# Two-layer graph kernel on 8 cores: PE's filling products left out, early and behind the last tile of adj

## The chip, the cores and the metric

The kernel runs on the 8 NeuronCores of one Trainium2 chip, four to a die. Each core computes its own 512 of 4096 nodes' outputs and exchanges nothing with the others. The metric is the device time of the slowest core, in microseconds (us).

Names of engines: PE is TensorE (matrix products; its clock is granted at 1.2 or 2.4 GHz, shown as 0.50 or 1.00), PEld its weight loads, DVE is VectorE, ACT is ScalarE, POOL is GpSimd, SP is SyncE, which here only issues loads.

## What is computed

```python
def reference(x, adj, ...):                       # x 4096x128, adj 4096x4096, f32
    h = jnp.maximum(_layernorm(x), 0.0)
    agg = adj @ h
    msg = relu(agg @ W_msg.T + b_msg)
    x = x + gru_cell(msg, h, W_ih, W_hh, b_ih, b_hh)
    h = jnp.maximum(_layernorm(x), 0.0)
    cos = beta * (h @ h.T) / (norm2 @ norm2.T + EPS)
    P = softmax(cos + (1.0 - adj) * NEG, axis=1)
    x = x + P @ h
```

The aggregation needs all rows of adj on every core, since each core needs layer 2's keys and values of all 4096 nodes for its own 512 queries.

## The kernel before

**Tiling.** Nodes are rotated so that a core's own 512 come first. Rows of adj are worked in nine blocks of 4, 4, 4, 4, 4, 4, 4, 2, 2 tiles of 128 nodes (`BLOCKS`). For each block PE sums 32 products of h0 (normalised x, one weight tile of 128x128 per tile of nodes) with a stretch of adj of 128x512 (128x256 for the two last blocks) into a bank of PSUM (`aggregate`, L998). Pieces of adj are 1 MB loads for two pieces; half of them is used whole, in f32 (L1018), the others are split by ACT and DVE into two f16 parts (three products, L1021 to L1023). An f32 product has two rows in the trace.

**Start.** The core's x comes in three groups, tiles 0 to 3, 4 to 11 and 12 to 31 (`GROUPS`). DVE makes their statistics, ACT the tiles of h0 (L456), and in block 0 PE waits for each tile of h0 (`s_h0`, L1017) and for the pieces of adj. Tiles 0 to 3 use the first load, into the mask ring, tiles 4 to 7 the second, tiles 8 to 31 are loaded into the adj ring.

**Behind a block.** Message and GRU products (L1028), turning of the GRU's output (L987, `turn_gru`), residual, statistics, inverse roots by Newton steps on DVE (L769 to L787), turning of the keys (`keys`), their parts k_hi (ACT L524) and k_lo (DVE L811). Then for each tile t of keys `logits(t)`, 3 products of 128x512 f16 (L1101 to L1103), the mask added on DVE (L843), two exponentials on ACT (L552, L553), the low part p_lo on DVE (L858) and `weigh(t)`, 12 products of 128x128 f16 (L1116 to L1119). For tiles 28 to 31 `weigh` first adds to the denominators, with 128x1 products (L1108), at tile 28 also of the f32 sum of all earlier tiles. DVE's output (L935, L938) follows the last denominators and the last `weigh`.

**Order.** Each engine's order is written by hand in one loop over slots s; a slot is one 128x512 stretch of adj. Tables (`STEP`, `PRE_STEP`, `LAST_STEP`) say how many slots behind a block's end each of its steps stands. Slots 0 to 255 hold the aggregation (`UNITS` is 256), slots 256 to 313 what is left behind the last tile of adj. There are no more products of adj there, and what is left is the chain of the last block and the tiles 25 to 31 of layer 2.

**Filling products.** `keep_busy_early(n)` (L1138) issues n turns of the unit matrix into the bank `OUT`, which nothing uses yet: 72 ahead of slot 0 and 12 ahead of slot 4 (`EARLY_FILL`, `FILL_AFTER`), so behind tiles 0 to 3. `keep_busy_late(n)` (L1143) issues n products of 128x128 f16 of the queries with themselves into unused columns of the denominators' bank, behind a wait for aggT of the last block. `LATE_FILL` places them at slots 256+18, +27, +52 and +65. The loop's last slot is 256+57, so the fourth entry (40 products) is never reached: the program holds 64 + 68 + 40 = 172 of them. No result uses any of it.

Of the kernel before, what the change touches and what calls it, by code (L numbers as in the profile page):

```python
# [60 lines left out]
    "candidate's part": 19, "statistics": 20, "aggregated": 20, "means": 20, "inverse": 27, "inverse's end": 38,  # L61
    "lengths": 39, "values": 39,
}
EARLY_FILL, FILL_AFTER = (72, 12), (4,)
LATE_FILL = ((18, 64), (27, 68), (52, 40), (65, 40))
MASK_LEAD = 1
INVERSE = 12

# [47 lines left out]
def build_program():  # L116
# [868 lines left out]
    def _(pe):  # L985
# [152 lines left out]
        def keep_busy_early(n):  # L1138

            for _ in range(n):  # L1140
                turn(OUT[:, 0:P], ident[:, :])
# [10 lines left out]
        for s in range(LAST + 1):  # L1152
            if s in FILL_AFTER:
                keep_busy_early(EARLY_FILL[1 + FILL_AFTER.index(s)])
            for offset, n in LATE_FILL:
                if s == UNITS + offset:
# [95 lines left out]
```

How the kernel before makes its waits and increments, by code:

```python
    def wait_lo(engine, n):  # L329
        engine.wait_ge(s_lo, split_count(n) + 1)
# [1 line left out]
    def wait_split_buffer(engine, n):  # L333
        i = split_count(n)
        if i >= SPLIT:
            last = max(m for m in range(n) if not whole(m) and split_count(m) == i - SPLIT)
            engine.wait_ge(s_agg, last + 1)
# [1 line left out]
    def wait_piece_used(engine, n):  # L340
        if whole(n):
            engine.wait_ge(s_agg, n + 1)
            if n < NPC:
                engine.wait_ge(s_mx, max(n, 1))
        else:
            wait_lo(engine, n)
# [7 lines left out]
    def wait_piece(engine, n):  # L355
        load = n // 2
        if load < MRING:
            engine.wait_ge(s_mring[load], 16)
        else:
            engine.wait_ge(s_ring[PLACE[load] % RING], 16 * (PLACE[load] // RING + 1))
# [20 lines left out]
    @block.sync  # L382
# [13 lines left out]
        def load_mask(g):  # L396
            sp.wait_ge(s_add, Q * (g - MRING + 1))
            sp.dma_start(masks(g).rearrange("p q c -> p (q c)"), adj_in[g, :, :]).then_inc(s_mring[g % MRING], 16)
# [9 lines left out]
        load_x(2)  # L409
        for place in range(2, MRING + RING):
            load(place)
        sp.dma_start(wT[:, :, :], w_in).then_inc(s_w, 16)
        for s in range(LAST + 1):
            place = s // Q + RING
            if s % Q == Q - 1 and MRING + RING <= place < NLOAD:
                load(place)
            if s in MASK_LOAD:
                load_mask(MASK_LOAD[s])
        sp.wait_ge(s_o, 1)
        sp.dma_start(out, o_sb[:, :, :]).then_inc(s_out, 16)
        sp.wait_ge(s_flag, 1)
        eps_counts = sp.value_load(flag[0:1, 0:1])
```

## Time and profile before

| what | value |
|---|---|
| time, median of 3 runs | 335.9 us (335.51 to 360.55) |
| profiled execution, its own time | 337.04 us |
| its span, slowest core (core 2) | 335.5 us |
| spans of all cores | 331.9 to 335.5 us |
| PE busy, core 2 | 320.6 us (96%), 1759 products |
| DVE busy | 278.7 us (83%) |
| ACT busy | 209.3 us (62%) |
| mean granted clock of PE, core 2 | 0.988 |
| HBM | 227 GB/s over the span |

Busy time is what an engine spent in its instructions. A product's length in the timeline holds its way through the array too, and products overlap: 0.38 us is one of 128x512 f16, while the next begins 0.22 us behind it. The granted clock is written where it changes; ahead of its first change a row shows 1.00. All runs but the one of 360.55 us agree within 0.5%.

### The profile page before, as it was taken

The page shows a single profiled execution, that of the slowest core. Times are in us where ns is not written, and L with a number is a line of the kernel's source. Part 1 is how long each engine was busy: PE and PEld are TensorE (multiplying, and loading weights), DVE is VectorE, ACT ScalarE, POOL GpSimd, SP SyncE. Part 2 cuts the span into 40 slices and gives each one's busy share as a digit, 9 for nine tenths or more (in the row PEclk, how much of TensorE's full clock was granted, in tenths as well). Part 3 has the DMA queues.
Part 4 walks back from the last instruction along what each step waited for, and adds up shares of the span by engine and source line. Part 5 has one row for each costly group of instructions (what it writes and reads, how often), then busy time and mean ns, then how long its engine had stood idle before and what let it go on. Part 6 is the DMA issues. An engine that isn't in the chain of part 4 may idle for free.

```text
span 335.5 us, 6408 instructions; the slowest of 8 cores (331.9 to 335.5 us)
## 1 busy us (share of the span) xinstructions
PE 320.6 (96%) x1759; PEld 183.9 (55%) x1759; DVE 278.7 (83%) x592; ACT 209.3 (62%) x395; POOL 1.2 (0%) x9
## 2 busy tenths in 40 slices
PE   7977999999999999999999999999999999999984
PEld 7733444544445554554455445554455578876863
DVE  2558994977788998899898988898889988888874
ACT  2135816367858775678567856796497767367442
POOL 1000000000000000000000000000000000000000
PEclk9978999999999999999999999999999999999999
DMA  7998697779962899379957997579938992300001
GB/s 190 321 350 300 208 320 246 244 280 292 301 264 65 317 322 301 126 305 287 320 217 259 283 303 284 216 247 306 357 127 292 286 341 92 127 2 2 3 2 35
DMA packets 11125, 76.66 MB, mean 229 GB/s; under 512 B 1488, under 2 KB 1488, under 8 KB 2000
## 3 DMA queue, kind: packets, MB, share of 16 engines
q1 hardware_dynamic: 10800, 76.22, 67.8%
q8 instruction: 16, 0.26, 0.3%
q14 instruction: 21, 0.17, 0.2%
q10 hardware_dynamic: 288, 0.00, 0.0%
HBM read 75.96 MB, written 0.26 MB: 227 GB/s over the span
## 4 chain that ended last, share of the span: by engine, by line
PE 77%; DVE 8%; DMA 6%; issue 5%; ACT 2%; DVEq 1%; SPq 0%; ACTq 0%
PE ps L1018 23%; PE ps L1028 13%; PE ps L1023 9%; PE ps L1021 9%; PE ps L1022 9%; DMA xs<-x_nodes 6%; PE ps L987 4%; PE ps L1101 2%; PE ps L1103 2%; PE ps L1102 2%; PE ps L1116 1%; PE ps L1119 1%; PE ps L1118 1%; DVE stats L618 1%; DVE p L843 1%
## 5 line engine op out<-in xcount | busy, mean ns | idle before, releaser
L658 DVE SCALAR_TENSOR_TENSOR split_lo<-adj_ring,split_hi 128x1024 f16<-128x1024 f32 x76 | 91.0, 1220 | 3.2 <-ACT split_hi L467 3.2
L1018 PE MATMUL ps<-adj_ring,h 128*128 128x512 f32 (+1 forms) x216 | 89.3, 554 | 2.0 <-ACT h L456 2.0
L467 ACT ACTIVATE split_hi<-adj_ring 128x1024 f16<-128x1024 f32 x76 | 75.8, 1044 | 0.0
L1018 PEld LDWEIGHTS ps<-adj_ring,h 128*128 128x128 f32 x216 | 40.7, 193 | 38.6 <-issue 35.5
L1021 PE MATMUL ps<-split_hi,h_hi 128*128 128x512 f16 (+1 forms) x172 | 60.9, 354 | 0.0
L1022 PE MATMUL ps<-split_lo,h_hi 128*128 128x512 f16 (+1 forms) x172 | 60.9, 354 | 0.0
L1023 PE MATMUL ps<-split_hi,h_lo 128*128 128x512 f16 (+1 forms) x172 | 60.9, 354 | 0.0
L552 ACT ACTIVATE p_hi<-p,p_bias 128x512 f16<-128x512 f32 x32 | 22.9, 715 | 21.9 <-DVE p L843 21.8
L1028 PE MATMUL ps<-msgT,wT 128*128 128x512 f32 (+1 forms) x54 | 25.3, 550 | 0.7 <-ACT zT L498 0.5
L1023 PEld LDWEIGHTS ps<-split_hi,h_lo 128*128 128x128 f16 x172 | 16.8, 98 | 16.0
L1022 PEld LDWEIGHTS ps<-split_lo,h_hi 128*128 128x128 f16 x172 | 16.8, 98 | 15.7 <-issue 5.0
L843 DVE SCALAR_TENSOR_TENSOR p<-ps,keys_part_of_logits,mask_ring 128x512 f32<-128x512 f32 x32 | 23.9, 747 | 1.6 <-issue 0.9
L1021 PEld LDWEIGHTS ps<-split_hi,h_hi 128*128 128x128 f16 x172 | 16.8, 98 | 14.1 <-issue 3.6
L1028 PE MATMUL ps<-hT,wT 128*128 128x512 f32 (+1 forms) x54 | 23.6, 545 | 0.0
L1119 PE MATMUL ps<-xs,p_lo 128*128 128x128 f16 x128 | 23.0, 219 | 0.0
L1118 PE MATMUL ps<-xs,p_hi 128*128 128x128 f16 x128 | 23.0, 219 | 0.0
L1116 PE MATMUL ps<-xs,p_hi 128*128 128x128 f16 x128 | 23.0, 219 | 0.0
L553 ACT ACTIVATE p<-p,p_bias 128x512 f32<-128x512 f32 x32 | 22.6, 707 | 0.0
L858 DVE TENSOR_TENSOR p_lo<-p,p_hi 128x512 f16<-128x512 f32 x32 | 22.0, 687 | 0.5 <-ACT p L553 0.5
L502 ACT ACTIVATE nT<-tT,bias 128x512 f32<-128x512 f32 (+1 forms) x9 | 6.1, 675 | 23.7 <-DVE tT L707 23.7
L852 DVE TENSOR_TENSOR p_sum<-p_sum,p 128x512 f32<-128x512 f32 x28 | 19.2, 686 | 0.0
L511 ACT ACTIVATE z<-x_rest,mean_neg 128x128 f32<-128x128 f32 x28 | 9.0, 390 | 15.3 <-DVE mean_neg L760 15.3
(121 smaller groups left out, 441.4 us busy)
## 6 DMA issues: line engine op xcount, KB each, us to landing
adj_ring<-adj_t SPq DMA_DIRECT2D x62, 1024.0 KB, 8.9
mask_ring<-adj_t SPq DMA_DIRECT2D x8, 1024.0 KB, 6.3
xs<-x_nodes SPq DMA_DIRECT2D x1, 1280.0 KB, 18.6
xs<-x_nodes SPq DMA_DIRECT2D x1, 512.0 KB, 10.9
wT<-weights_t SPq DMA_DIRECT2D x1, 448.0 KB, 28.5
xs<-x_nodes SPq DMA_DIRECT2D x1, 256.0 KB, 3.3
out_nodes<-x_rest SPq DMA_DIRECT2D x1, 256.0 KB, 2.5
bias<-biases ACTq DMA_DIRECT2D x1, 3.5 KB, 3.5
```

The source lines that it names most:

```text
L467: nc.scalar.activation(split_hi[:, split_buffer(n), :], piece(n), ACT.Copy, scale=A_SCALE).then_inc(s_hi, 1)
L552: nc.scalar.activation(p_hi[:, t % PB, :], p32[:, t % PB, :], ACT.Exp, bias=p_bias[:, :], scale=NEG)
L658: nc.vector.scalar_tensor_tensor(out=split_lo[:, split_buffer(n), :], in0=piece(n), scalar=A_SCALE, in1=split_hi[:, split_buffer(n), :], o ...
L843: nc.vector.scalar_tensor_tensor(out=p32[:, t % PB, :], in0=LOG[t % 2], scalar=part[:, t:t + 1], in1=masks(g)[:, t % Q, :], op0=ALU.mult, ...
L1018: last = nc.tensor.matmul(sums, lhsT=h0[:, j, :], rhs=piece(n)[:, part], start=j == 0, stop=j == NT - 1)
L1021: nc.tensor.matmul(sums, lhsT=h0_hi[:, j, :], rhs=hi, start=j == 0, stop=False)
L1022: nc.tensor.matmul(sums, lhsT=h0_hi[:, j, :], rhs=lo, start=False, stop=False)
L1023: last = nc.tensor.matmul(sums, lhsT=h0_lo[:, j, :], rhs=hi, start=False, stop=j == NT - 1)
L1028: return nc.tensor.matmul(dst, lhsT=wT[:, w, :], rhs=rhs, start=start, stop=stop, skip_group_check=True)
L1116: nc.tensor.matmul(sums, lhsT=block_cols(hi, r), rhs=vals_hi[:, t, :], start=t == 0 and r == 0, stop=False, skip_group_check=True)
L1118: nc.tensor.matmul(sums, lhsT=block_cols(hi, r), rhs=vals_lo[:, t, :], start=False, stop=False, skip_group_check=True)
L1119: last = nc.tensor.matmul(sums, lhsT=block_cols(lo, r), rhs=vals_hi[:, t, :], start=False, stop=final, skip_group_check=True)
```

## The change

Three constants: both groups of early turns and all late products are left out. The functions stay and are called with 0, or not at all; the wait that each late group had for aggT of the last block goes with it (`weigh` of tile 28 has the same wait at L1128).

```diff
-EARLY_FILL, FILL_AFTER = (72, 12), (4,)
-LATE_FILL = ((18, 64), (27, 68), (52, 40), (65, 40))
+EARLY_FILL, FILL_AFTER = (0, 0), (4,)
+LATE_FILL = ()
```

The orders of DVE, ACT, POOL and SP are the same before and after. Only PE's differs, in four places. At the program's start, on PE (ident is the unit matrix, mask_ring and adj_ring hold adj, h is h0):

```order
 L984 UNCONDITIONAL_BRANCH
-L987 MATMUL ps<-ident 128x128 x72
-L1018 MATMUL ps<-mask_ring,h 128x512 x4
-L987 MATMUL ps<-ident 128x128 x12
-L1018 MATMUL ps<-mask_ring,h 128x512 x4
+L1018 MATMUL ps<-mask_ring,h 128x512 x8
 L1018 MATMUL ps<-adj_ring,h 128x512 x16
 L987 MATMUL ps<-ident,h 128x128 x4
```

PE's first work is now the product of tile 0, and tiles 4 to 7 stand right behind tiles 0 to 3.

Behind the last tile of adj, on PE, between the last GRU product and `logits(29)`:

```order
 L1119 MATMUL ps<-xs,p_lo 128x128
 L1028 MATMUL ps<-msgT,wT 128x256
-L1147 MATMUL ps<-q_hi 128x128 x64
 L1101 MATMUL ps<-q_hi,k_hi 128x512
 L1102 MATMUL ps<-q_lo,k_hi 128x512
```

`logits(29)` stands right behind the last GRU product now. A little later, on PE, between the turning of the last GRU output and `weigh(28)`:

```order
 L1119 MATMUL ps<-xs,p_lo 128x128
 L987 MATMUL ps<-ident,gT 128x128 x2
-L1147 MATMUL ps<-q_hi 128x128 x68
 L1108 MATMUL ps<-ones,p_sum 128x1 x4
 L1108 MATMUL ps<-ones,p_hi 128x1 x4
```

The sums for the denominators follow the turned GRU output directly. The 40 products between `logits(31)` and `weigh(30)` go in the same way.

## Rows read from the trace of the kernel before

**Rows 1.** the page, part 1: busy time, share and instructions of each engine

```profile
PE 320.6 (96%) x1759; PEld 183.9 (55%) x1759; DVE 278.7 (83%) x592; ACT 209.3 (62%) x395; POOL 1.2 (0%) x9
```

**Rows 2.** spans and granted clock of three cores: us, mean clock

```profile
core 2: 335.5 us, clock 0.988
core 3: 332.1 us, clock 0.999
...
core 6: 335.4 us, clock 0.989
```

**Rows 3.** timeline of PE, core 2, first 42 us: start, length, engine, line, operation, [idle before <- releaser]

```profile
1.97 10.35 PE L987 MATMUL ps<-ident 128*128 128x128 f32 x72 [1.97 <-POOL ones L440]
12.16 3.60 PE L1018 MATMUL ps<-mask_ring,h 128*128 128x512 f32 x8
15.60 1.47 PE L987 MATMUL ps<-ident 128*128 128x128 f32 x12
19.04 5.37 PE L1018 MATMUL ps<-mask_ring,h 128*128 128x512 f32 x8 [1.98 <-ACT h L456]
...
30.05 12.23 PE L1018 MATMUL ps<-adj_ring,h 128*128 128x512 f32 x24 [1.95 <-ACT h L456]
```

**Rows 4.** busy us of PE, PEld, DVE, ACT, POOL; PEclk, DMA share, GB/s; core 2

```profile
2.00:4.00 2.00, 2.00 (x10) 2.00 (x11) 0.00 (x0) 1.49 (x2) 0.28 (x1) 1.00 1.01 276
...
8.00:10.00 2.00, 2.00 (x21) 2.00 (x20) 0.00 (x0) 1.58 (x4) 0.00 (x0) 1.00 0.80 258
...
22.00:24.00 2.00, 2.00 (x4) 0.68 (x2) 2.00 (x12) 0.00 (x0) 0.00 (x0) 0.56 1.06 352
```

**Rows 5.** timeline of PE, core 0: the first products

```profile
11.64 3.67 PE L1018 MATMUL ps<-mask_ring,h 128*128 128x512 f32 x8 [0.28 <-DMA mask_ring<-adj_t]
```

**Rows 6.** timeline of PE, core 3: products of block 0

```profile
28.50 10.54 PE L1018 MATMUL ps<-adj_ring,h 128*128 128x512 f32 x24 [1.63 <-ACT h L456]
```

**Rows 7.** timeline of PE, core 6: products of block 0

```profile
21.72 6.68 PE L1018 MATMUL ps<-mask_ring,h 128*128 128x512 f32 x8 [4.36 <-ACT h L456]
28.23 13.90 PE L1018 MATMUL ps<-adj_ring,h 128*128 128x512 f32 x32
```

**Rows 8.** timeline of PE, core 2, behind the last tile of adj

```profile
309.73 3.74 PE L1147 MATMUL ps<-q_hi 128*128 128x128 f16 x64
313.30 0.38 PE L1101 MATMUL ps<-q_hi,k_hi 128*128 128x512 f16 x1
...
316.27 0.41 PE L987 MATMUL ps<-ident,gT 128*128 128x128 f32 x2 [0.82 <-DVE gT L727]
316.52 3.96 PE L1147 MATMUL ps<-q_hi 128*128 128x128 f16 x68
320.45 1.02 PE L1108 MATMUL ps<-ones,p_sum 128*128 128x1 f32 x8
...
322.21 0.39 PE L987 MATMUL ps<-ident,z 128*128 128x128 f32 x2
...
324.30 0.38 PE L1101 MATMUL ps<-q_hi,k_hi 128*128 128x512 f16 x1 [0.84 <-DVE k_lo L811]
...
326.43 2.40 PE L1147 MATMUL ps<-q_hi 128*128 128x128 f16 x40
328.98 0.24 PE L1108 MATMUL ps<-ones,p_hi 128*128 128x1 f16 x4 [0.15 <-DVE p_lo L858]
```

**Rows 9.** timeline of DVE, core 2, behind the last tile of adj

```profile
313.69 0.68 DVE L858 TENSOR_TENSOR p_lo<-p,p_hi 128x512 f16<-128x512 f32 x1
...
316.05 0.75 DVE L843 SCALAR_TENSOR_TENSOR p<-ps,keys_part_of_logits,mask_ring 128x512 f32<-128x512 f32 x1
...
318.96 0.69 DVE L858 TENSOR_TENSOR p_lo<-p,p_hi 128x512 f16<-128x512 f32 x1
...
323.51 0.16 DVE L780 SCALAR_TENSOR_TENSOR ln_y<-ln_t,ln_y 128x4 f32<-128x4 f32 x1
323.62 0.42 DVE L811 SCALAR_TENSOR_TENSOR k_lo<-ps,k_hi 128x256 f16<-128x256 f32 x1
```

## The prediction, on record before the result

> **What bounds the kernel.** I read the page first: PE is busy for 320.6 of 335.5 us [rows 1], so PE is the candidate everywhere, and what has to be found are the stretches where it is not. The list of cores says that cores 2 and 6 are among the slowest and that core 3 is 3.4 us faster, with a granted clock of 0.999 against 0.988 [rows 2]. The timeline of PE over the first 42 us explains that gap. After block 0's products of tiles 12 to 31 begin, core 2 needs until 30.05 + 12.23 = 42.28 for 24 rows (12 tiles) [rows 3]; core 3 until 28.50 + 10.54 = 39.04 for the same [rows 6]; core 6 until 28.23 + 13.90 = 42.13 [rows 7]. Taken from the spans, 293.2, 293.1 and 293.3 us are left. So from that point every core needs 293.2 us, whatever came before: the time is the end of that group on the slowest core, plus 293.2.
>
> That end has two sources. One is arrival: PE waits for h0 at tile 4 until 19.04 us on core 2 and 21.72 on core 6, and at tile 12 until 28.50 on core 3 and 30.05 on core 2 [rows 3, 6, 7]. The other is the clock. The 24 rows take 10.54 us at full clock (0.43 each, core 3) and 12.23 on core 2. PE had been idle from 17.07 to 19.04 there, and the stretch from 22 to 24 us shows 0.56, which is the 1.2 GHz level for 1.76 of its 2 us [rows 3, 4]. Core 6 was idle for 4.36 us and then took 6.68 us for 8 rows that take 3.60 at full clock; the next 32 rows, 13.90 us, are all at full clock [rows 3, 7]. So idle stretches of 2 us and more were followed by the low level here, and it ended again under unbroken work: by 23.8 on core 2, which had resumed at 19.04, and by about 28 on core 6, which had resumed at 21.72. That is 5 to 6.5 us of work, half of it or more at the low level.
>
> Behind the last tile of adj it is different. There the chain runs DVE, ACT, DVE, with PE in small pieces; PE's filling products are 4, 4 and 2.4 us long [rows 8]. Each of them ends before PE is wanted, or its end does no harm, as the next part shows.
>
> **The change, early part.** The 72 turns run from 1.97 to 12.32. Without them PE starts when the first load of adj has landed: core 0 waited for it, past its turns, until 11.64 [rows 5]. That is at the earliest a few us before 12.16, where core 2 began [rows 3]. Nothing is gained by an earlier start, since tile 4 is waited for until 19.04 on core 2 with 1.98 us idle. What can be lost is the clock. The rows of windows show no change of clock at the start (1.00 in both rows), but the count of turns does: 10 in 2 to 4 us, 21 in 8 to 10 us [rows 4]. PE ran the first at half rate, so it starts at the low level, and the turns bring it up. Without them the 8 rows of tiles 0 to 3 run at 0.86 instead of 0.43: 6.9 us instead of 3.4. Begun at 11.64 they end at 18.5; still ahead of h0 at 19.04 (core 2) and 21.72 (core 6). The cover is the chain of x's statistics, 0.5 us thick by these numbers on core 2 and 3.2 on core 6; without it each late us would go into the end of block 0, unless tile 12 is waited for anyway, as on core 2.
>
> What follows is a matter of the clock at tile 4. After the change PE works longer on tiles 0 to 3 and is idle for a shorter time before tile 4, or works as before and is idle as before. Bounds from the rows: at best core 2 loses nothing, its last group takes 10.54 us, and core 6 gets back the 6.68 - 3.60 = 3.1 us; then core 2 still has to wait until 30.05, ends at 40.6, and the kernel is 1.7 us shorter (all cores would have to be lucky). At worst core 2 meets the low level for 3.1 us' worth of loss in place of 1.7 behind 30.05: 1.4 us longer. Core 6 already pays the long price. I take 0 between these.
>
> The Trainium skill, in TensorE: Matmul & The Clock Gate, Part 4, says that turns in transpose mode do not count as work for the clock, as products do. By that rule the 84 turns never raised the clock and taking them out changes nothing early. The doubled count of turns in [rows 4] speaks against it. The sum would be the same; the bounds of -1.7 and +1.4 would close to 0.
>
> **The change, late part, if the clock stayed.** The first group (64) stands ahead of `logits(29)`; that tile's add on DVE (L843) comes at 316.05 [rows 9], behind DVE's own queue, while the products, begun at 313.30 and 0.22 us apart, were over by 314.2. `weigh(27)` needs p_lo from 313.69 + 0.68 = 314.4 [rows 9]. No gain. The second (68) ends at 320.45 and does hold PE: `weigh(28)` could begin at 318.96 + 0.69 = 319.65 [rows 9]. So the keys' turn at 322.21 would come 0.8 us earlier; but k_lo at 323.62 stands in DVE's order behind the inverse roots, whose last step begins at 323.51 [rows 9]. No gain again, and PE waits 0.84 us for k_lo [rows 8]. The third (40) ends at 326.43 + 2.40 = 328.83 and PE then waits 0.15 us more for p_lo [rows 8]. The sum at a constant clock is 0: that cover is DVE's chain.
>
> **The late part, with the clock.** Without the fillings, PE does `logits(29)` and `weigh(26)` from 309.7 to 311.1, is idle until 314.4, does `weigh(27)` (12 products at 0.056 us, as the 64 in 313.30 - 309.73 = 3.57 [rows 8]), is idle until 316.27, turns two tiles, and is idle until 319.65. That is 1.0 us of work in 8.5, far emptier than what was followed by the low level in block 0. I expect 0.50 there. Prices, from doubling each row's distance (as the f32 rows show it; below, an operation held up by its latency or weight load might not change):
> - the two turns at 316.27: +0.2, which goes through residual, statistics and roots;
> - at 319.85 the f32 sums, 8 rows in 0.89 us, 1.8; 8 narrow products 0.4 for 0.2; `weigh(28)` 1.3 for 0.67. The keys' turn comes at 323.4, not 322.21, and k_lo at 324.2 to 324.4, not 323.62;
> - `weigh(29)` then ends at 325.4: `logits(30)` 1.1 later than 324.30;
> - `logits(30)` and `logits(31)`, each 0.65 longer. Their effect on DVE's last add is +1.8 in all, since part was wait;
> - the last two `weigh`, 0.86 us each at full clock: their second half no longer fits into the gap between two p_lo, and the last is 0.9 longer: +1.1.
> Together +2.9 us, if it stays low to the end. But from 319.85 PE would then work without a break for over 5 us, and in block 0 such work brought the clock back after 5 to 6.5 us; the soonest I allow is 3.3 us. If it is back at 323, only k_lo's 0.4 is left. Between 0.4 and 2.9 I take the middle, 1.7.
>
> **Sum.** 0 + 1.7. Against the profiled execution, 337.04 us (span 335.5 and 1.5 around it), that is 338.7. Its time is 1.1 above the median of 335.9, so the median after is forecast at 335.9 + 1.7 = 337.6 us.
>
> **Rivals.**
> - Both parts at their bad ends, low clock to the end and long in block 0: 335.9 + 2.9 + 1.4 = 340.2. For it: idle at the start precedes everything on every core, and the slowest of eight counts. Against: core 6 pays most of that already.
> - The clock doesn't fall in the tail, or block 0 gets better by 1.7: 334.2 to 336. For it: core 3 was idle for 1.63 us ahead of tile 12 and kept 0.999 [rows 2, 6]. Against: the tail is far emptier than that.
> - Clearly slower: block 0 stays at the low level throughout. 40 rows at 0.43 more are 17.2 us; it passes 2% (6.7 us) once about 12 rows more than now are slow, beside the tail's 1.7. It would give 343 to 355. Against: cores 2 and 6 both came up again within 7 us.
> - Clearly faster: the fillings were in the way after all. 3.6 + 3.9 + 2.4 = 9.9 us, 326.0. [Rows 8, 9] speak against each of them.
>
> **How the numbers follow.** Forecast case (336 to 339) 0.50; both bad (339 to 342) 0.19; nothing or a gain of up to 2 us 0.22; clearly slower 0.06; clearly faster 0.03. Faster by over 2% is 0.03, slower 0.06, within 0.91; 2% is about what a measurement of this kernel can tell from no change. The range from 334.5 to 340.3 leaves out the two clear cases and a little of the edges, and takes in both bounds of each part.
>
> **What would show it.** Right: no L1147 rows; granted clock 0.50 somewhere between 312 and 325; first products at distance 0.86; p_sum's row at 320.45 earlier and longer; logits(30) later than before, counted from the end of block 0; that end at 40.5 to 43.7 on the slowest core. Wrong in the tail: clock at 1.00 there, or low and the end unmoved, which would mean that narrow products don't follow the clock. Wrong early: an end of block 0 past 44, or a distance other than 293.2 up to slot 256.

## The result, and the profile after

The changed kernel takes 337.74 us (median of 20 executions), the kernel before in the same comparison 336.18 us. The ratio is 1.0039, with a 95% interval of 1.0026 to 1.0052: slower by 0.26 to 0.52%, and within 2%. 337.6 was forecast, so the time came out as predicted. The two terms of the sum did not: both missed, in opposite directions, and that they met at the forecast is luck. The experiments are about these terms. (The medians include executions in which the cores of one die ran at a lower clock, one at 360.55 us before and two at 382.57 and 383.28 after; the ratio leaves them out.)

The profiled execution took 336.38 us, which is 1.4 below its own median, as that of before was 0.9 above the median of its comparison. The two profiles alone would therefore say that the change gained 0.7 us. They serve for where time goes, not for how much in all.

Part 1 of the page, against [rows 1]:

```profile
PE 302.6 (90%) x1503; PEld 165.9 (50%) x1503; DVE 278.7 (83%) x592; ACT 209.2 (62%) x395; POOL 1.2 (0%) x9
```

256 products are gone (84 + 172) and with them 18.0 us of PE's busy time; the time did not fall. Now the cores, span and mean granted clock, against [rows 2]:

```profile
core 0: 334.8 us, clock 0.970
core 1: 332.8 us, clock 0.967
core 2: 333.4 us, clock 0.978
...
core 6: 334.5 us, clock 0.960
```

Every core lost clock, and the cores lie closer together than before (332.8 to 334.8 us; before, 331.9 to 335.5). The timeline of PE from the start, on core 2, answers to [rows 3]:

```profile
9.83 6.29 PE L1018 MATMUL ps<-mask_ring,h 128*128 128x512 f32 x8 [9.83 <-DMA mask_ring<-adj_t]
19.09 5.08 PE L1018 MATMUL ps<-mask_ring,h 128*128 128x512 f32 x8 [2.97 <-ACT h L456]
24.01 3.60 PE L1018 MATMUL ps<-adj_ring,h 128*128 128x512 f32 x8
28.33 10.54 PE L1018 MATMUL ps<-adj_ring,h 128*128 128x512 f32 x24 [0.72 <-ACT h L456]
```

PE starts when the first load of adj is there, at 9.83, and the 8 rows of tiles 0 to 3 take 6.29 us instead of 3.60: the low level, as forecast. Its cover held. But block 0's last group starts at 28.33, not at 30.05 as in [rows 3], and ends at 38.87 (28.33 + 10.54). Over the eight cores that end is at 37.3 to 39.2, before at 38.6 to 42.3. From there to the end of the span core 0 takes 334.8 - 39.17 = 295.6 us (its last group ends at 39.17), where 293.2 was the rule before.

So there are two effects of opposite sign. The later one, on core 0, the slowest: busy time of PE, PEld, DVE, ACT and POOL in stretches behind the last tile of adj, then PEclk, DMA share and GB/s:

```profile
308.00:310.00 2.00, 0.06 (x2) 0.00 (x0) 2.00 (x5) 0.00 (x0) 0.00 (x0) 1.00 0.00 0
310.00:312.00 2.00, 0.62 (x7) 0.66 (x8) 2.00 (x4) 1.93 (x5) 0.00 (x0) 0.84 0.00 0
312.00:314.00 2.00, 1.47 (x10) 0.83 (x8) 1.41 (x4) 0.58 (x2) 0.00 (x0) 0.50 0.00 0
...
318.00:320.00 2.00, 2.00 (x21) 2.00 (x22) 1.18 (x8) 0.00 (x0) 0.00 (x0) 0.50 0.03 8
320.00:322.00 2.00, 2.00 (x26) 1.94 (x24) 0.58 (x4) 0.38 (x1) 0.00 (x0) 0.50 0.00 0
322.00:324.00 2.00, 2.00 (x12) 1.09 (x10) 1.24 (x7) 1.11 (x3) 0.00 (x0) 0.50 0.00 0
324.00:326.00 2.00, 1.38 (x5) 0.40 (x3) 1.38 (x3) 0.67 (x2) 0.00 (x0) 0.74 0.00 0
326.00:328.00 2.00, 0.23 (x9) 0.26 (x10) 1.50 (x4) 1.94 (x4) 0.00 (x0) 1.00 0.00 0
328.00:330.00 2.00, 2.00 (x34) 1.83 (x31) 0.88 (x2) 0.00 (x0) 0.00 (x0) 0.61 0.01 4
```

The clock falls to 0.50 at the end of the empty stretch (0.84 in 310 to 312), stays there through `weigh(28)`, the turned keys, `weigh(29)` and both `logits`, returns at about 325, and falls again in the last `weigh`. The timeline of PE over the same part, core 0, against [rows 8]:

```profile
313.13 0.66 PE L987 MATMUL ps<-ident,gT 128*128 128x128 f32 x2 [0.31 <-DVE gT L727]
317.55 1.84 PE L1108 MATMUL ps<-ones,p_sum 128*128 128x1 f32 x8 [3.77 <-DVE xs L821]
319.25 0.24 PE L1108 MATMUL ps<-ones,p_hi 128*128 128x1 f16 x4
319.36 0.24 PE L1108 MATMUL ps<-ones,p_lo 128*128 128x1 f16 x4
...
320.70 0.63 PE L987 MATMUL ps<-ident,z 128*128 128x128 f32 x2
...
322.62 0.63 PE L1101 MATMUL ps<-q_hi,k_hi 128*128 128x512 f16 x1
...
327.77 0.24 PE L1108 MATMUL ps<-ones,p_hi 128*128 128x1 f16 x4 [2.39 <-DVE p_lo L858]
```

Counted from the end of block 0, on core 2 before and core 0 now, the last GRU output is turned at 274.0 in both (316.27 - 42.28 and 313.13 - 39.17). `logits(30)` begins at 282.0 before and at 283.45 now, 1.4 later, and PE no longer waits for k_lo: DVE does. Its timeline shows where the chain changed hands, against [rows 9]:

```profile
320.62 0.16 DVE L780 SCALAR_TENSOR_TENSOR ln_y<-ln_t,ln_y 128x4 f32<-128x4 f32 x1
321.91 0.42 DVE L811 SCALAR_TENSOR_TENSOR k_lo<-ps,k_hi 128x256 f16<-128x256 f32 x1 [1.13 <-ACT k_hi L524]
```

k_lo used to follow the roots at once; now DVE is idle for 1.13 us until the slow turn of the keys and k_hi are done.

### The profile page after: what moved, and what is told of

It is laid out like the page before. It is cut to its first block, busy times and chain, and to the rows that moved or that the text cites. A ratio compares the mean times of both kernels' runs of the same rounds, so it can differ in the third digit from the quotient of the medians.

```text
span 334.8 us, 5893 instructions; the slowest of 8 cores (332.8 to 334.8 us)
## 1 busy us (share of the span) xinstructions
PE 302.6 (90%) x1503; PEld 165.9 (50%) x1503; DVE 278.7 (83%) x592; ACT 209.2 (62%) x395; POOL 1.2 (0%) x9
## 4 chain that ended last, share of the span: by engine, by line
PE 80%; DVE 7%; issue 5%; DMA 5%; ACT 1%; DVEq 1%; SPq 0%; ACTq 0%
PE ps L1018 23%; PE ps L1028 13%; PE ps L1023 9%; PE ps L1022 9%; PE ps L1021 9%; DMA xs<-x_nodes 5%; PE ps L987 4%; PE ps L1116 2%; PE ps L1119 2%; PE ps L1118 2%; PE ps L1101 2%; PE ps L1103 2%; PE ps L1102 2%; DVE stats L618 1%; PE ps L1108 1%
## 5 line engine op out<-in xcount | busy, mean ns | idle before, releaser
L1018 PE MATMUL ps<-adj_ring,h 128*128 128x512 f32 (+1 forms) x216 | 87.6, 546 | 1.6 <-ACT h L456 1.0
L1116 PE MATMUL ps<-xs,p_hi 128*128 128x128 f16 x128 | 25.1, 230 | 3.3 <-DVE p_lo L858 3.3
L1119 PE MATMUL ps<-xs,p_lo 128*128 128x128 f16 x128 | 25.4, 232 | 0.0
L1118 PE MATMUL ps<-xs,p_hi 128*128 128x128 f16 x128 | 25.4, 232 | 0.0
L1023 PEld LDWEIGHTS ps<-split_hi,h_lo 128*128 128x128 f16 x172 | 16.8, 98 | 16.0
L1022 PEld LDWEIGHTS ps<-split_lo,h_hi 128*128 128x128 f16 x172 | 16.8, 98 | 15.7 <-issue 5.0
L1021 PEld LDWEIGHTS ps<-split_hi,h_hi 128*128 128x128 f16 x172 | 16.8, 98 | 14.1 <-issue 3.6
L1018 PE MATMUL ps<-mask_ring,h 128*128 128x512 f32 x16 | 8.9, 708 | 14.5 <-DMA mask_ring<-adj_t 11.2
## 6 DMA issues: line engine op xcount, KB each, us to landing
wT<-weights_t SPq DMA_DIRECT2D x1, 448.0 KB, 29.1
```

What stands on the lines that cost most here:

```text
L1018: last = nc.tensor.matmul(sums, lhsT=h0[:, j, :], rhs=piece(n)[:, part], start=j == 0, stop=j == NT - 1)
L1021: nc.tensor.matmul(sums, lhsT=h0_hi[:, j, :], rhs=hi, start=j == 0, stop=False)
L1022: nc.tensor.matmul(sums, lhsT=h0_hi[:, j, :], rhs=lo, start=False, stop=False)
L1023: last = nc.tensor.matmul(sums, lhsT=h0_lo[:, j, :], rhs=hi, start=False, stop=j == NT - 1)
L1116: nc.tensor.matmul(sums, lhsT=block_cols(hi, r), rhs=vals_hi[:, t, :], start=t == 0 and r == 0, stop=False, skip_group_check=True)
L1118: nc.tensor.matmul(sums, lhsT=block_cols(hi, r), rhs=vals_lo[:, t, :], start=False, stop=False, skip_group_check=True)
```

## The experiments

Below, "distance" is a core's span less the end of its block 0 (the last product ahead of the turned h), and "landing" is the time from issue to landing of x's third group (1280 KB), both as means over the eight cores of one profile. Times and ratios come from several executions beside the kernel before. None of the kernels leaves out or changes a part of what is computed; only work that no result uses differs.

**One part alone.** Only the early turns left out:

```diff
-EARLY_FILL, FILL_AFTER = (72, 12), (4,)
+EARLY_FILL, FILL_AFTER = (0, 0), (4,)
```

> Only the 84 early turns are left out; the late products stay. Theory (the change is two terms of opposite sign): behind the end of block 0 every core needs 293.2 us as before, with the granted clock at 1.00 up to the last product, and block 0 ends earlier on the slowest core than the 42.3 of before (in the profile of the changed kernel it ended at 37.3 to 39.2), so the time falls by 0.5 to 1.5 us, ratio 0.995 to 0.999. Rival (the early part is worth nothing and the tail alone is the whole +1.6): ratio 0.999 to 1.001. Rival (a cold start costs): ratio 1.001 to 1.005, a block 0 that ends past 42 on some core.

334.96 us against 335.83; ratio 0.9974, 0.9952 to 0.9996. The distance is 293.05, every core between 292.99 and 293.13. Block 0 ends at 37.2 to 40.3. The first theory holds: the tail is untouched, and the early turns cost time. Core 5, the slowest, shows that the low level is not gone from block 0:

```profile
12.14 6.58 PE L1018 MATMUL ps<-mask_ring,h 128*128 128x512 f32 x8 [12.14 <-DMA mask_ring<-adj_t]
21.23 5.37 PE L1018 MATMUL ps<-mask_ring,h 128*128 128x512 f32 x8 [2.51 <-ACT h L456]
26.44 13.90 PE L1018 MATMUL ps<-adj_ring,h 128*128 128x512 f32 x32
```

Only the late products left out:

```diff
-LATE_FILL = ((18, 64), (27, 68), (52, 40), (65, 40))
+LATE_FILL = ()
```

> Only the late products are left out; the 84 early turns stay. Theory: the distance from the end of block 0 to the end grows from 293.2 to about 295.7 us, as in the profile of the changed kernel, and nothing early takes it back: +2.5 us, ratio 1.006 to 1.009. Rival (the tail is the whole of the change, early is zero): +1.6 us, ratio 1.003 to 1.006, distance 294.8.

338.76 against 335.83; ratio 1.0084, 1.0055 to 1.0112. The distance is 295.65 (294.7 to 296.5), 2.5 above that of before. As the theory had it. The two parts together make 0.9974 x 1.0084 = 1.0058, with an interval of about 1.002 to 1.009 (the two half widths added as squares); the change itself measured 1.0039. The intervals overlap, so nothing says that the parts act on each other.

**Which late group does it.**

```diff
-LATE_FILL = ((18, 64), (27, 68), (52, 40), (65, 40))
+LATE_FILL = ((27, 68),)                # e4: second only
+LATE_FILL = ((18, 64), (27, 68))       # e5: without the third
+LATE_FILL = ((27, 68), (52, 40))       # e6: without the first
```

> Early turns as before; of the late products only the second group (68, ahead of weigh(28)) stays. Theory (the low clock in weigh(28), the turned keys, weigh(29) and logits(30) is most of the tail's 2.5 us, and 4 us of work raise or keep the clock there): the distance behind block 0 is 293.6 to 294.4, ratio 1.001 to 1.004. Rival (each group is worth its share, the clock falls before the second group and is low for 68 slow products, which then hold PE up): distance 295.5 or more, ratio 1.007 or more.

> Early turns as before; of the late products the groups 64 and 68 stay, the 40 between logits(31) and weigh(30) are left out. Theory (the clock falls about 3 us behind the start of an idle stretch, so the gap of 2.4 us ahead of weigh(30) lets only the very last products run slowly): distance behind block 0 is 293.1 to 293.8 us, ratio 1.000 to 1.002. Rival (each group is worth its share of the 2.5 us): distance 293.8 to 294.2, ratio 1.002 to 1.003. Second rival (any gap left empty costs the whole): distance 295 or more, ratio 1.006 or more.

> Early turns as before; of the late products only the first group (64, between the last GRU product and logits(29)) is left out, the groups 68 and 40 stay. Theory (the empty 3.3 us that this leaves lowers the clock ahead of the second group, whose 68 products then run at half rate, end about 3 us later and hold weigh(28) and the turned keys up; the third group, on the same slow clock, does so too): as dear as with the second group alone, distance 294.5 to 295.7, ratio 1.006 to 1.010. Rival (the 68 products bring the clock back in time): distance 293.2 to 293.8, ratio 0.999 to 1.002.

| late groups kept | distance, mean (lowest, highest) | ratio, 95% interval |
|---|---|---|
| all (before) | 293.2 (293.0, 293.4) | 1 |
| first, second | 293.8 (293.1, 294.2) | 1.0017, 0.9993 to 1.0040 |
| second, third | 294.3 (293.2, 295.3) | 1.0034, 1.0013 to 1.0056 |
| second | 294.8 (293.4, 295.7) | 1.0081, 1.0053 to 1.0109 |
| none | 295.65 (294.7, 296.5) | 1.0084, 1.0055 to 1.0112 |

By the mean distance the third group is worth 0.6 us, the first 1.1, both 1.6, and all three 2.5, so each adds a part. The times say so less clearly: leaving out the first and the third together costs as much as leaving out all (1.0081 and 1.0084). Without the third I had given 293.1 to 293.8 as the theory and 293.8 to 294.2 as "its share"; 293.8 is at the limit of both, so neither is shown. Without the first, neither the dear case (294.5 or more) nor the free one came. The timeline of PE on core 1 of that kernel shows why it lies between:

```profile
314.93 0.66 PE L987 MATMUL ps<-ident,gT 128*128 128x128 f32 x2 [0.92 <-DVE gT L727]
315.38 5.32 PE L1147 MATMUL ps<-q_hi 128*128 128x128 f16 x68
320.54 1.00 PE L1108 MATMUL ps<-ones,p_sum 128*128 128x1 f32 x8
```

The 68 products start at the low level and take 5.32 us where they took 3.96 [rows 8]; they bring the clock back on the way, but end 1.4 us later and hold `weigh(28)` up. The slow work is not saved, it is done by the filling. With the second group alone my theory (distance 293.6 to 294.4, ratio 1.001 to 1.004) missed: the mean is 294.8, the slowest cores lie at 295.2 to 295.7 and set the time, as dear as with none, and the ratio is the rival's. That this group alone keeps the clock up is refuted.

**Why the early turns cost time.** In the profiles at hand h0 of tile 12 came later with the turns than without: ACT begins it at 28.4 to 29.1 us with 72 turns and at 27.1 to 27.6 with none, as means over the cores. What ends that chain is x's third group, which DVE waits for on every core. DVE and ACT on core 2 of the kernel before:

```profile
21.64 3.96 DVE L618 BATCH_NORM_STATS2 stats<-xs 128x6 f32<-128x128 f32 x20 [3.33 <-DMA xs<-x_nodes]
...
29.42 7.81 ACT L456 ACTIVATE h<-xs,ln_shift,ln_scale 128x128 f32<-128x128 f32 x20 [1.68 <-DVE ln_shift L642]
```

Theory A: the turns, at work beside the loads, delay its landing. Theory B: landing varies anyway. First the number of turns, then their kind:

```diff
-EARLY_FILL, FILL_AFTER = (72, 12), (4,)
+EARLY_FILL, FILL_AFTER = (36, 12), (4,)    # e7
+EARLY_FILL, FILL_AFTER = (0, 12), (4,)     # e11
+EARLY_FILL, FILL_AFTER = (144, 12), (4,)   # e10
+EARLY_FILL, FILL_AFTER = (72, 32), (4,)    # e3
```

> 36 turns in place of 72 ahead of tile 0, everything else as before the change. Theory A (the turns, while they run beside the loads, make x's third group land later: 18.0 us from issue to landing as a mean over four profiles with 72 turns, 16.6 over two with none): in between, 17.0 to 17.6, ratio 0.997 to 1.000. Theory B (landing varies between executions and the turns have no part in it): landing anywhere from 16.3 to 18.3, ratio 1.000 within 0.002. Theory C (the turns pay by a clock that is up at tile 0): with 36 of them, 7 us at the low level's rate, the clock is up as well, ratio 1.000.

> No turns ahead of tile 0, the 12 behind tile 3 stay, late products as before. Theory A: x's third group lands as without any, 16.3 to 17.0 us as a mean over the cores, ratio 0.996 to 0.999, as with no early turns at all. Theory B: landing at the mean of all profiles so far, 17.3 or more, ratio 1.000.

> 144 turns ahead of tile 0 in place of 72 (the suspected cause doubled), late products as before. They end at about 19.2 us, tiles 0 to 3 follow, and PE has no more idle stretch before block 0's end, which the sum 19.2 + 3.4 + 1.2 + 17.2 puts at 41.0 us at full clock on every core. If the turns delay x's third group (theory A), its landing is as late as with 72 or later, mean over the cores 17.8 to 19 us; if landing only varies by chance (theory B), the mean may lie anywhere from 16.3 to 18.3. The clock in block 0 is 1.00 on all cores; time 334.5 to 336.5 us.

> As before the change, with 32 turns in place of 12 behind tile 3, so that PE works until about 19.0 us while it waits for tile 4. If the idle stretch before tile 4 is what lowers the clock in block 0, the granted clock stays at 1.00 from 19 us on, on most cores, the slowest block 0 ends at 40 to 41 in place of 42.3, and the time falls by 1 to 2 us, ratio 0.994 to 0.998. If the low level comes from something else (arrival, the dies), nothing moves: ratio 0.999 to 1.001. If the turns are in the way of tile 4, ratio above 1.001.

| turns ahead of tile 0, behind tile 3 | landing, us | end of block 0, mean and latest | ratio, 95% interval |
|---|---|---|---|
| 0, 0 (the change itself) | 16.3 | 38.3, 39.2 | |
| 0, 0 (late products kept) | 16.8 | 38.8, 40.3 | 0.9974, 0.9952 to 0.9996 |
| 0, 12 | 17.0 | 39.2, 40.8 | 0.9970, 0.9952 to 0.9988 |
| 36, 12 | 17.0 | 39.2, 40.4 | 0.9974, 0.9955 to 0.9993 |
| 72, 12 (five profiles) | 17.6 to 18.2 | 39.7 to 40.5, 41.0 to 42.8 | 1 |
| 72, 32 | 18.3 | 40.5, 42.4 | 1.0022, 0.9996 to 1.0048 |
| 144, 12 | 17.7 | 42.0, 42.6 | one execution, 337.99 us |

The five profiles with (72, 12) are those of before and of the four kernels that change only the late products. All six with 72 turns lie at 17.57 or above, all four with 0 or 36 at 17.01 or below. Single cores overlap (15.2 to 18.8 us with 0 or 36, 16.4 to 20.2 with 72), and each row is one execution; but by chance alone (theory B) such an order of ten means would be rare, 1 in 210, and three kernels with fewer turns are faster, each by an interval that leaves out 1.

The clock is not what the kernel with 36 turns gains by: in it PE is idle for 3.5 to 5.4 us ahead of tile 4, and the rows of tiles 4 to 7 take 5.35 to 6.74 us on all eight cores, no better than before (5.24 to 6.68 on seven of eight); the gain is the same as with none.

Twice the turns did not delay landing further: 17.7, just under the 17.8 to 19 of theory A. Why not is open: DVE begins on the group at 19.0 to 22.1 us there, so it is still under way while the second half of the turns runs. There PE itself is the bound: it is without an idle stretch and at full clock on every core in block 0, and yet ends at 42.0, because it starts on tile 0 at 19.4 to 20.6. I had put that end at 41.0, and the time of its one execution missed my 334.5 to 336.5.

In the kernel with 32 turns behind tile 3 the expected gain did not come, though the clock did: tiles 4 to 7 take 3.6 to 3.7 us on seven of eight cores, where before one did. Core 6 shows both halves of it:

```profile
15.66 3.66 PE L987 MATMUL ps<-ident 128*128 128x128 f32 x32
20.76 3.67 PE L1018 MATMUL ps<-mask_ring,h 128*128 128x512 f32 x8 [1.44 <-ACT h L456]
25.98 3.67 PE L1018 MATMUL ps<-adj_ring,h 128*128 128x512 f32 x8 [1.55 <-DMA adj_ring<-adj_t]
31.61 10.54 PE L1018 MATMUL ps<-adj_ring,h 128*128 128x512 f32 x24 [1.96 <-ACT h L456]
```

All of block 0 is at full rate here (3.67 and 10.54), and it ends at 42.15 all the same, since h0 of tile 12 is there only at 31.6. The clock was gained and a late arrival took it back. Whether the 20 further turns delayed the landing is not shown (18.3, beside 17.6 to 18.2).

Then the kind of filling, with late products as before. In e8 a product of one column takes the place of each turn, in e9 f16 products of a tile of ones (set by POOL) with 120 and 20 in place of 72 and 12:

```diff
-                turn(OUT[:, 0:P], ident[:, :])
+                nc.tensor.matmul(OUT[:, 0:1], lhsT=ident[:, :], rhs=ones[:, :], start=True, stop=True,
+                                 skip_group_check=True)                                     # e8
+                nc.tensor.matmul(OUT[:, 0:P], lhsT=p_hi[:, 0, 0:P], rhs=p_hi[:, 0, 0:P], start=True, stop=True,
+                                 skip_group_check=True)                                     # e9
```

> The 84 early turns are replaced by 84 products of one column (the unit matrix as weights, 128x1), late products as before. If what delays x is PE's reading and writing of data beside the loads, the landing of x's third group goes down to 16.5 to 17.3 us, block 0 ends earlier and the ratio is 0.996 to 0.999. If it is that PE has instructions to fetch or is at work at all, landing stays at 17.6 to 18.3 and the ratio is 1.000. On the clock: if weight loads count as work, the products of tiles 0 to 3 take 3.6 us as before; if only columns that stream through count, 5 to 6.7 us.

> The early turns are replaced by f16 products of 128x128 columns of a tile that holds ones (120 ahead of tile 0, 20 behind tile 3, about as long as the 72 and 12 turns); late products as before. Theory A1 (PE's stream of f32 turns beside the loads is what makes x's third group land late, and f16 has half the bytes): landing 16.5 to 17.4 us, ratio 0.997 to 0.999. Theory A2 (any streaming work of PE does it, whatever its bytes): 17.6 to 18.3 us, ratio 1.000. On the clock both expect what the turns gave: full rate within 6 us, the products of tiles 0 to 3 in 3.6 us.

The one-column kernel took 356.76 us, ratio 1.0621 (1.0590 to 1.0653), which no theory of mine had. Its timeline of PE on core 0:

```profile
1.98 30.85 PE L1141 MATMUL ps<-ones,ident 128*128 128x1 f32 x144 [1.98 <-POOL ones L440]
32.70 6.47 PE L1018 MATMUL ps<-mask_ring,h 128*128 128x512 f32 x8
39.01 2.73 PE L1141 MATMUL ps<-ones,ident 128*128 128x1 f32 x24
```

72 products of one column are 144 rows of 0.214 us each, for 31 us without a pause; tile 0 waits behind them until 32.70, and block 0 ends at 60.3 on the average, 20 us later than before, which is most of the loss. And the clock never came up: the 8 rows behind them still take 6.47 us. Only those real products raised it, and the 24 rows that follow are twice as fast (0.114 each). So 31 us of one-column products with their weight loads left the clock low, while 10 us of turns of 128 columns brought it up. Landing in this kernel was 17.1. With f16 products it was 16.9, block 0 ended at 39.0 (latest 40.3), and the time was 335.46 against 335.86, ratio 0.9994 (0.9976 to 1.0012): the landing speaks for PE's own traffic of data (theory A1), the time can't tell it from either theory.

## Why the prediction was right, and which of its steps were not

- **The split at the end of block 0** held where it was used: with the late products in place the distance is 292.9 to 293.4 on every core for 0, 36 and 72 turns and for the f16 filling. It let the two parts be measured apart. It is no law: with 144 turns the distance is 293.5 to 294.2 and with one-column products 292.9 to 294.3, for a reason that is open.
- **"Nothing is gained by an earlier start" and the early term of 0** missed. That PE's start doesn't matter was right, as was the price of the slow first products (6.9 forecast, 6.3 on core 2) and their cover. What failed is the early term of 0, which weighed the clock and took arrival as fixed ("core 2 still has to wait until 30.05"): with the turns x's third group lands about a microsecond later. Left out, they give 0.9 us back (335.83 to 334.96). That lies inside my bounds of -1.7 and +1.4, but these came from the clock alone.
- **The tail's 1.7** was too small by about 1: left out alone, the late products cost 2.9 us in time and 2.5 in distance. The mechanism and most prices were as forecast: clock at 0.50; the turns of the GRU output 0.66 for 0.41 (+0.25 for +0.2); 8 rows of sums in 1.70 (1.8 forecast); a `weigh` in 1.24 (1.3); `logits(30)` 1.4 later (1.1). The f16 sums of one column did not slow down at all (0.21 us for 8, 0.4 forecast). Two steps failed.

One is the start. "`weigh(28)` could begin at 319.65" looked at p_lo alone; `weigh(28)` also waits for the low parts of its block's values (`values_low`, L821), and that wait ends last. On DVE, core 2 before and core 0 after:

```profile
319.57 0.42 DVE L821 TENSOR_TENSOR xs<-h,xs 128x256 f16<-128x256 f32 x1
...
316.67 0.42 DVE L821 TENSOR_TENSOR xs<-h,xs 128x256 f16<-128x256 f32 x1
```

After the change the row of p_sum starts 0.46 us behind the end of this step (317.55 and 317.09). Before, 0.46 behind its end (319.99) is 320.45, and there it started, with the filling in place. So the second group did not hold PE up. Counted from the end of block 0, the row begins at 278.2 before (320.45 - 42.28) and at 278.4 after (317.55 - 39.17), not at the 277.6 that 319.85 stands for: the slow work began 0.8 us later than forecast.

The other is the clock's return, "between 0.4 and 2.9 I take the middle", with 3.3 us as the soonest. The clock was back 4.8 to 7.5 us after PE had resumed, as the stretches of 2 us of the eight cores give it; on core 0 that is from 317.55 to about 325, behind both `logits`. On the prediction's scale, with block 0 ending at 42.28, it came at 325.4 to 328.3, on no core as early as the 323 of the low case. The prediction's own 5 to 6.5 us from block 0 would have put it at 324.9 to 326.4, and by its own prices that leaves the 1.1 of `logits(30)` at least; the 3.3 us had no row behind them. Core 2 shows this price by itself:

```profile
320.00:322.00 2.00, 2.00 (x26) 1.94 (x24) 0.66 (x3) 0.38 (x1) 0.00 (x0) 0.50 0.00 0
322.00:324.00 2.00, 1.60 (x11) 0.80 (x9) 1.51 (x8) 1.11 (x3) 0.00 (x0) 0.92 0.00 0
```

There the clock returns at about 322.3, before `logits(30)` at 322.35, and stays up; the distance is 333.4 - 38.87 = 294.5, 1.3 above the rule. Core 0 pays the slow `logits` too and, as the gap ahead of `weigh(30)` lowers the clock once more, slow products at the end: 2.4.

- **The sum** came out because the two misses have opposite signs: -0.9 and +2.9 where I had 0 and +1.7. By the ratio of the change's own comparison it is +1.3, with an interval of 0.9 to 1.7 (0.39%, 0.26 to 0.52%, of 336.18); by the medians +1.6. That this fits +1.7 is luck, not a sum that was right.
- **The rule on turns.** The Trainium skill says, in TensorE: Matmul & The Clock Gate, Part 4, that turns in transpose mode don't count as work for the clock. The runs here disagree: behind 72 turns the products of tiles 0 to 3 take 3.6 to 3.7 us on every core of the kernel before, without them 5.1 to 6.3 on every core of the changed kernel.
- **The rivals.** Clearly slower and clearly faster did not come. "The clock doesn't fall in the tail" fell: 0.50 on every core. "Both bad" was half right: it was bad late and good early.

A version that beats both kernels follows: no turns ahead of tile 0, the late products kept. It measured 334.94 and 334.96 us in two forms (0, 12 and 0, 0), ratios 0.9970 and 0.9974, both intervals below 1. The two forms can't be told apart.

## What to carry to other kernels

Split a run where one engine becomes the bound and stays it: an event there, on every core, turns one noisy total into two clean terms, and shows when a small sum hides two larger ones. Here filling products paid where the idle gaps lie in the chain that sets the end; at the start, where everything waits for loads, they cost more than the clock gave back. The kind of filling matters: products of one column left the clock low here and held the first real product up until 32.70, for 6% of the time. Try the filling as a size, not as on or off. And where filling seems to hold an engine up, list every wait of the work behind it before booking a gain.

## What the runs showed that I had not expected

- PE filled for 31 us with one-column products stayed at the low rate throughout; f32 turns of 128 columns and f16 products of 128 columns brought the clock up within 10 us.
- 72 turns of the unit matrix, 10 us of PE alone, go with a landing of a 1280 KB load at 17.6 to 18.3 us, against 16.3 to 17.0 with 36 or none. Through which resource they meet is open: f16 and one-column fillings land at 16.9 and 17.1, which points to PE's own streams of data. The number of PE's products does not explain it (140 in the f16 kernel, 84 before), but no run here separates it from chance for good.
- The clock came back 4.8 to 7.5 us after work had resumed in the tail, where the prediction read 5 to 6.5 from block 0. On core 0 the first 1.9 us of that work are one-column sums (317.55 to 319.46), of the kind that left the clock low for 31 us above; that they delayed the return is not shown.
